# A second staging tile for the weight preloads of a two-layer transformer kernel

### What is the reference?

```python
xn = _layernorm(x)
x = x + _L0_attn_ref(xn, Wq, Wkv, Wk, Wv, Wo, q_g, k_g) \
      + _L0_ffn_ref(xn, router_prob, ..., q_w, k_w, v_w, o_w, ...)
xn = _layernorm(x)
x = x + _L1_attn_ref(xn, w_q, w_k, w_v, w_o) \
      + _L1_ffn_ref(xn, W_r, W_k, W_v, mu_r, mu_k)
```

### What was edited?

`_cast_load` takes an optional second stage tile with a semaphore of its own. Chunks go to the two tiles by turns, and the load of a chunk waits for the cast that last read its tile; the first two loads wait for all of VectorE's work issued before the call. Twelve preloads pass a second tile: wq (two halves, 128x512 chunks), wkv (128x128), wosel, q, k, v and ow of the first layer, wq1 and wo1 (128x1024), wk1 and wv1 (128x256). The two small ones, wk and wv of one chunk each, keep one. The load of Epair, which now uses a semaphore that a preload may also use, gets a wait for all VectorE work before it, and the mask loads stand behind Epair.

```diff
-def _cast_load(b, es, name, dram_ap, rows, cols, stage, slot=6, scale=None):
+def _cast_load(b, es, name, dram_ap, rows, cols, stage, slot=6, scale=None,
+               stage2=None, slot2=7):
     n = rows // 128
     out = b.sb(name + "_b", [128, n * cols], BF16, es)
+    stages = [stage, stage2] if stage2 is not None else [stage]
+    slots = [slot, slot2] if stage2 is not None else [slot]
+    castc = [b.cnt["ve"]] * len(stages)
     for c in range(n):
-        ld = b.ld(lambda e, c=c: e.dma_start(
-            out=stage[:, 0:cols], in_=dram_ap[128 * c:128 * c + 128, :]),
-            waits=[("ve", b.cnt["ve"])], slot=slot)
+        sb_ = c % len(stages)
+        stg = stages[sb_]
+        ld = b.ld(lambda e, c=c, stg=stg: e.dma_start(
+            out=stg[:, 0:cols], in_=dram_ap[128 * c:128 * c + 128, :]),
+            waits=[("ve", castc[sb_])], slot=slots[sb_])
         if scale is None:
-            b.ve(lambda e, c=c: e.tensor_copy(out[:, cols * c:cols * c + cols],
-                                              stage[:, 0:cols]),
-                 waits=[ld], inc="ve")
+            castc[sb_] = b.ve(lambda e, c=c, stg=stg: e.tensor_copy(
+                out[:, cols * c:cols * c + cols], stg[:, 0:cols]),
+                waits=[ld], inc="ve")
...
     stage = b.sb("l0a_stage", [128, 512], F32, esQ)
+    stageB = b.sb("l0a_stageB", [128, 512], F32, esQ)
...
-    wkv_b = _cast_load(b, esQ, "l0a_wkv", caps["wkv"], 1024, 128, stage)
+    wkv_b = _cast_load(b, esQ, "l0a_wkv", caps["wkv"], 1024, 128, stage,
+                       stage2=stageB)
...
-    lE = b.ld(lambda e: e.dma_start(out=Epair[:], in_=caps["Epair"][:]), slot=7)
+    lE = b.ld(lambda e: e.dma_start(out=Epair[:], in_=caps["Epair"][:]),
+              waits=[("ve", b.cnt["ve"])], slot=7)
```

More of the change, by code:

```diff
@@ L223, in emit_ln_xnT @@
     es.close()
-def _cast_load(b, es, name, dram_ap, rows, cols, stage, slot=6, scale=None):
+def _cast_load(b, es, name, dram_ap, rows, cols, stage, slot=6, scale=None,
+               stage2=None, slot2=7):
     n = rows // 128
     out = b.sb(name + "_b", [128, n * cols], BF16, es)
+    stages = [stage, stage2] if stage2 is not None else [stage]
+    slots = [slot, slot2] if stage2 is not None else [slot]
+    castc = [b.cnt["ve"]] * len(stages)
     for c in range(n):
-        ld = b.ld(lambda e, c=c: e.dma_start(
-            out=stage[:, 0:cols], in_=dram_ap[128 * c:128 * c + 128, :]),
-            waits=[("ve", b.cnt["ve"])], slot=slot)
+        sb_ = c % len(stages)
[3 more added lines that the diff above has]
+            waits=[("ve", castc[sb_])], slot=slots[sb_])
         if scale is None:
-            b.ve(lambda e, c=c: e.tensor_copy(out[:, cols * c:cols * c + cols],
-                                              stage[:, 0:cols]),
-                 waits=[ld], inc="ve")
-        else:
[L239 to L242, removed]
+            castc[sb_] = b.ve(lambda e, c=c, stg=stg: e.tensor_copy(
+                out[:, cols * c:cols * c + cols], stg[:, 0:cols]),
+                waits=[ld], inc="ve")
+        else:
+            castc[sb_] = b.ve(lambda e, c=c, stg=stg: e.tensor_scalar(
+                out[:, cols * c:cols * c + cols], stg[:, 0:cols], scale, None,
+                OP.mult),
+                waits=[ld], inc="ve")
     return out
@@ L313, in emit_l0a @@
         wq_b = _cast_load(b, esQ, f"l0a_wq{half}",
-                          caps["wq"][:, 512 * half:512 * half + 512], 1024, 512, stage)
+                          caps["wq"][:, 512 * half:512 * half + 512], 1024, 512, stage,
+                          stage2=stageB)
         ve_tail = b.cnt["ve"]
@@ L571, in emit_l0a @@
     stage3 = b.sb("l0a_stage3", [128, 1024], F32, esO)
-    wo_b = _cast_load(b, esO, "l0a_wo", caps["wosel"], 1024, 1024, stage3)
+    stage3B = b.sb("l0a_stage3B", [128, 1024], F32, esO)
+    wo_b = _cast_load(b, esO, "l0a_wo", caps["wosel"], 1024, 1024, stage3,
+                      stage2=stage3B)
     PO = b.ps("l0a_PO", [128, 1024], F32, esO)
@@ L709, in qk_pass @@
         stage = b.sb(f"l0f_stage_{which}", [128, 1024], F32, esP)
-        wT_b = _cast_load(b, esP, f"l0f_{which}w", wT_dram, 1024, 1024, stage)
+        stageB = b.sb(f"l0f_stageB_{which}", [128, 1024], F32, esP)
+        wT_b = _cast_load(b, esP, f"l0f_{which}w", wT_dram, 1024, 1024, stage,
+                          stage2=stageB)
         bia = b.sb(f"l0f_{which}b", [128, 8], F32, esP)
@@ L770, in emit_l0ffn @@
     stageV = b.sb("l0f_stageV", [128, 1024], F32, esV)
-    vwT_b = _cast_load(b, esV, "l0f_vw", caps["vwT"], 1024, 1024, stageV)
+    stageVB = b.sb("l0f_stageVB", [128, 1024], F32, esV)
+    vwT_b = _cast_load(b, esV, "l0f_vw", caps["vwT"], 1024, 1024, stageV,
+                       stage2=stageVB)
     vb1024 = b.sb("l0f_vb1024", [1, 1024], F32, esV)
@@ L951, in emit_l0ffn @@
     stage4 = b.sb("l0f_stage4", [128, 1024], F32, esO)
-    owT_b = _cast_load(b, esO, "l0f_ow", caps["owT"], 1024, 1024, stage4)
+    stage4B = b.sb("l0f_stage4B", [128, 1024], F32, esO)
+    owT_b = _cast_load(b, esO, "l0f_ow", caps["owT"], 1024, 1024, stage4,
+                       stage2=stage4B)
     ob = b.sb("l0f_ob", [128, 8], F32, esO)
@@ L1113, in emit_l1a @@
     stage = b.sb("l1_stage", [128, 1024], F32, esP)
+    stageB = b.sb("l1_stageB", [128, 1024], F32, esP)
     cos4 = b.sb("l1_cos4", [128, T], F32, esP)
@@ L1117, in emit_l1a @@
     ls = b.ld(lambda e: e.dma_start(out=sin4[:], in_=caps["sin4"][:]), slot=1)
-    wq1_b = _cast_load(b, esP, "l1_wq", caps["wq1"], 1024, 1024, stage)
-    wk1_b = _cast_load(b, esP, "l1_wk", caps["wk1"], 1024, 256, stage)
-    wv1_b = _cast_load(b, esP, "l1_wv", caps["wv1"], 1024, 256, stage)
+    wq1_b = _cast_load(b, esP, "l1_wq", caps["wq1"], 1024, 1024, stage,
+                       stage2=stageB)
+    wk1_b = _cast_load(b, esP, "l1_wk", caps["wk1"], 1024, 256, stage,
+                       stage2=stageB)
+    wv1_b = _cast_load(b, esP, "l1_wv", caps["wv1"], 1024, 256, stage,
+                       stage2=stageB)
     P1m = []
@@ L1371, in emit_l1a @@
     stage3 = b.sb("l1_stage3", [128, 1024], F32, esO)
-    wo1_b = _cast_load(b, esO, "l1_wo", caps["wo1"], 1024, 1024, stage3)
+    stage3B = b.sb("l1_stage3B", [128, 1024], F32, esO)
+    wo1_b = _cast_load(b, esO, "l1_wo", caps["wo1"], 1024, 1024, stage3,
+                       stage2=stage3B)
     PO = b.ps("l1_PO", [128, 1024], F32, esO)
```

### Where does the old version spend its time?

The page is one execution under the profiler, slowest core; times in us unless marked ns, Lnnn a source line. Parts: engine busy times, 40 slices in busy tenths (PEclk is TensorE's granted clock), DMA queues, the critical chain, the costliest instruction groups (busy, mean ns, idle before and its releaser), DMA issues.

```text
span 15832.0 us, 129533 instructions; the slowest of 8 cores (15806.8 to 15832.0 us)
## 1 busy us (share of the span) xinstructions
PE 10115.2 (64%) x31892; PEld 2794.6 (18%) x32166; DVE 4262.3 (27%) x6881; ACT 4762.9 (30%) x4360; POOL 243.9 (2%) x456
## 2 busy tenths in 40 slices
PE   1321677777633568888830344888888888887466
PEld 0100122122210012222210011212112111111122
DVE  4446322222244431111124223111111111111254
ACT  0000455555000024444400000455555555552000
POOL 0000000000000000000000000000000000000000
PEclk9555555555556678888855555555555555555676
DMA  1000000000011000000033100000000000000111
GB/s 48 6 3 2 2 1 1 1 1 1 38 44 39 34 26 14 11 14 11 8 111 131 45 10 6 3 3 2 3 3 3 2 3 3 2 3 23 68 64 59
DMA packets 113302, 335.26 MB, mean 21 GB/s; under 512 B 17082, under 2 KB 37115, under 8 KB 111358
## 3 DMA queue, kind: packets, MB, share of 16 engines
q1 hardware_dynamic: 74752, 201.59, 3.8%
q0 software_dynamic: 37888, 125.37, 2.1%
HBM read 201.56 MB, written 125.34 MB: 21 GB/s over the span
## 4 chain that ended last, share of the span: by engine, by line
PE 59%; DVE 22%; issue 8%; DMA 7%; ACT 3%; DVEq 1%; SPq 0%; ACTq 0%; POOLq 0%; POOL 0%; PEldq 0%; another core or an unknown queue 0%
PE l_PS L1328 9%; PE l_PAV L1303 7%; PE l_PSM L1312 7%; PE l0a_PAV L509 5%; PE l0a_PS L528 4%; PE l0f_PSM L893 3%; PE l0f_PS L911 3%; PE l0f_PAV L882 3%; PE l0a_PQ L322 1%; DVE l0a_recip L560 1%; DVE l_recip L1360 1%; DVE l0f_rrow L937 1%; DMA as_f<-f 1%; PE l0a_PO L587 1%; PE l_PO L1385 1%
## 5 line engine op out<-in xcount | busy, mean ns | idle before, releaser
L1337 ACT ACTIVATE l_PT<-l_PS,l_cb 128x1024 bf16<-128x1024 f32 x2048 | 2281.5, 1114 | 2174.1 <-PE l_PS L1328 2168.2
L1328 PE MATMUL l_PS<-l_qw,l_kT 64*128 64x512 bf16 x4096 | 1630.3, 591 | 6.0 <-DMA l_qw<-qT1f 6.0
L534 ACT ACTIVATE l0a_PTexp<-l0a_PS,l0a_cb 128x1024 bf16<-128x1024 f32 x1152 | 1284.5, 1115 | 1142.7 <-PE l0a_PS L528 1132.4
L1303 PE MATMUL l_PAV<-l_PT,l_V 128*64 128x512 bf16 x4096 | 1309.0, 633 | 413.5 <-DVE l_PAV L1292 388.7
L920 ACT ACTIVATE l0f_PT<-l0f_PS,l0f_cb 128x1536 bf16<-128x1536 f32 (+1 forms) x704 | 1057.9, 1503 | 1127.7 <-PE l0f_PS L911 1025.5
L1312 PE MATMUL l_PSM<-l_PT,cs_onescol_bf 128*1 128x512 bf16 x4096 | 1209.0, 586 | 0.0
L509 PE MATMUL l0a_PAV<-l0a_PTexp,l0a_V 128*33 128x512 bf16 x2304 | 851.8, 585 | 535.3 <-DVE l0a_PAV L498 298.9
L1347 DVE COPY l_pavc<-l_PAV 128x512 f32<-128x512 f32 x64 | 44.3, 692 | 3695.9 <-PE l_PSM L1312 3695.9
L528 PE MATMUL l0a_PS<-l0a_qT_all,l0a_kT_all 32*128 32x512 bf16 x2304 | 912.3, 591 | 2.3 <-POOLq L98 2.3
L911 PE MATMUL l0f_PS<-l0f_qw,l0f_kTh 128*128 128x512 bf16 x1961 | 638.1, 443 | 22.9 <-DMA l0f_kTh<-kT0f 10.3
L882 PE MATMUL l0f_PAV<-l0f_PT,l0f_V 128*128 128x512 bf16 x2013 | 585.0, 398 | 51.7 <-ACT l0f_PT L920 48.3
(11 more groups left out here) (273 smaller groups left out, 8996.9 us busy)
## 6 DMA issues: line engine op xcount, KB each, us to landing
ln_x_x<-x SPq DMA_DIRECT2D x32, 512.0 KB, 3.2
a<-l0a_obuf POOLq DMA_DIRECT2D x32, 512.0 KB, 4.5
x<-x SPq DMA_DIRECT2D x32, 512.0 KB, 3.2
f<-l0f_zbuf POOLq DMA_DIRECT2D x32, 512.0 KB, 26.7
as_x<-x SPq DMA_DIRECT2D x32, 512.0 KB, 3.3
as_a<-a SPq DMA_DIRECT2D x32, 512.0 KB, 4.2
as_f<-f SPq DMA_DIRECT2D x32, 512.0 KB
x<-as_x1f POOLq DMA_DIRECT2D x32, 512.0 KB, 2.9
```

Of the source, the lines that this page charges most:

```text
L534: exp_t = b.act(lambda e, bb=bb: e.activation(PT[:, 1024 * bb:1024 * bb + 1024], PS[:, 1024 * bb:1024 * bb + 1024], AF.Exp, bias=cb[:], sc ...
L1303: b.pe(lambda e, kt=kt, g=g, ii=ii, bb=bb, last=last: e.matmul(PAV[64 * ii:64 * ii + 64, :], V1[:, 256 * kt + 64 * g:256 * kt + 64 * g + 6 ...
L1328: pe_s = b.pe(lambda e, kt=kt, v=v, ii=ii, bb=bb, qb_=qb_: e.matmul(PS[:, 1024 * bb + 512 * ii:1024 * bb + 512 * ii + 512], kT64[v][64 * i ...
L1337: exp_t = b.act(lambda e, bb=bb: e.activation(PT[:, 1024 * bb:1024 * bb + 1024], PS[:, 1024 * bb:1024 * bb + 1024], AF.Exp, bias=cb[:], sc ...
```

### What were the times without the change?

| | |
|---|---|
| time, median of 2 runs | 15826.13 us |
| profiled execution, its own time | 15833.55 us |
| its span, slowest core | 15832.0 us |
| spans of the 8 cores | 15806.8 to 15832.0 us |
| mean granted TensorE clock | 0.594 to 0.595 |
| PE busy (matmuls) | 10115.2 us, 64% |
| ACT busy | 4762.9 us, 30% |
| DVE busy | 4262.3 us, 27% |
| chain that ended last | PE 59%, DVE 22%, issue 8%, DMA 7%, ACT 3% |

### What was expected?

The prediction took one long chain of stages with barriers, TensorE bound in most, to set the end. Preload savings of 118 us, minus 6 and about 5, gave net 107 off 15826: 15719 us, range 15680 to 15775.

### Did it help?

Faster: a run takes 0.73% less time than it did.

| | time, median | against the kernel before |
|---|---|---|
| before, timed beside it | 15830.45 us (8 runs) | |
| after | 15711.12 us (15708.22 to 15725.36, 9 runs) | ratio 0.9927, interval [0.9916, 0.9937] |

The kernel became 119 us faster, 0.7%; the interval is 100 to 133 us. The profiled execution took 15721.22 us.

The account below looks back on a forecast made before the run.

Parts of the forecast that it names:

- Nothing runs beside a preload, so what it loses the end loses: Twelve weight preloads: TensorE idles for a DMA round trip per chunk, so time saved there shortens the whole kernel.
- Seven wide preloads at 10.2 us each, 71 in all: wosel, q, k, v, ow, wq1, wo1: from 29.0 us, first to last cast, to the existing two-tile loop's 18.8.
- Half off for the narrow ones, 47 us: Narrow preloads, latency more than bytes: 8 us off wkv, 18 off wk1 and wv1 together, 21 off wq.
- The 21 for wq: Two halves of the 512-wide wq preload, steps of about 3.2 us: half off, giving 21 us.
- The first chunk lands later, minus 6: Each preload's first chunk gains nothing and may land a little later beside a second load: minus 6 us.
- Epair behind the memsets, minus 5: Before the first mask product: Epair, then the masks, land behind eight memsets, about 5 us lost once.
- The other side, a lower granted clock because TensorE rests less: Strongest counter-case, on TensorE's 10115 busy us: 1% would cost 101 us, 2% would end near 15820 to 15830.

Follow-up runs that it names:

- the five changed kernels: Against the kernel before: the change itself 0.9927; it with one load in flight 1.0005, Epair's load freed 0.9918, a third tile 0.9896, second tile for wide preloads only 0.995.

### Why was the prediction right?

The forecast was 15719 us, 107 us less; measured were 15711 us, 119 less. The main cause is that the load of a weight chunk no longer waits for the cast of the chunk before: the DMA round trips of the preloads, during which TensorE has nothing to do, overlap. From first to last cast the preloads lost 133 us in all (8-core means of the two traces), a wait that the change added in the first attention took back 8, and with the load order made serial again, all else of the change kept, the kernel took as long as before (ratio 1.0005 [0.9995, 1.0014]).

- **Nothing runs beside a preload, so what it loses the end loses.** Right. TensorE stood 42.5 us for the last cast of wosel (the first attention's output weight) before and 30.6 us after, and the stage behind lasted 820 to 825 us in every kernel that was run. With the second tile only in the seven wide preloads, the kernel was 85 us faster than before (interval 55 to 103); their spans had lost 86, less 7.7 for the added wait.
- **Seven wide preloads at 10.2 us each, 71 in all, by the step of the kernel's own two-tile loop.** Right in kind, too small: they lost 85 us, 12.2 each. The loop in the last stage takes 18.0 to 18.3 us (8-core means of its three weights), and the row read was one core's 18.8; the preloads came to 17.3, and why they are nearly 1 us quicker than that loop stays open. And 29.0 us for one tile was one core's wosel, where the mean of all seven on 8 cores is 29.5. This is the largest error of size, 14 us.
- **Half off for the narrow ones, 47 us.** Right: they lost 21.2 (wq), 8.1 (wkv), 9.3 and 9.4 (wk1 and wv1), 48 together. The 21 for wq had no working of its own: half of 14 steps of 3.2 us would be 22. A 64 KB chunk of wkv took 2.2 us a step with 0.23 us of cast in it, so nearly all was waiting that two loads share. The Trainium skill, "DMA: Bandwidth & Descriptors", section "Anatomy of one DMA", puts a fixed 2.0 us on each DMA (fitted for those that GpSimd issues) and bytes over 436 GB/s on top. The traces come near it for loads issued by SyncE: 2.0 us a step without the cast at 64 KB, where an estimate by the Trainium skill's figures is 2.15, and 3.4 us from issue to cast at 512 KB, where the estimate is 3.2.
- **The first chunk lands later, minus 6.** Right in kind, far too large. As means of the 8 cores wosel's first chunk was cast 4.06 us after its issue, against 3.38 before, those of q, k and v 0.2 to 0.3 us later than before, and those of ow, wo1 and wkv no later than by 0.03: about 1 us for these seven together. What the second load does to the chunks behind is in the step already.
- **Epair behind the memsets, minus 5.** The mechanism was right, the size was 7.8 us as a mean of the cores; on the slowest VectorE stood 8.75 us where it had stood 0.48. The prediction gave the 5 no working. Epair is a small constant whose load now waits for eight VectorE memsets. In the trace after, Epair is issued at 1582.80, the masks wait for it until 1584.67, and VectorE goes on at 1591.46: two round trips one behind the other. With Epair's load freed the 8.75 went back to 0.48.
- **The other side, a lower granted clock because TensorE rests less.** The prediction's sum for it was wrong: 1% of TensorE's 10115 busy us would end near 15820, but 2% near 15921, and not at 15820 to 15830. It did not come: the mean granted clock of the cores was 0.594 to 0.595 before and 0.593 to 0.595 after, and 0.591 to 0.597 when the preloads were serial again. The preloads are some 300 of 15800 us.

The sum by the traces, 133.4 less 7.8, is 125.6 us, 18.6 more than the forecast 107: 14.4 from the wide preloads, 1.0 from the narrow ones, 6 from the first chunks (which the spans leave out), less 2.8 for the added wait. The 119 us by the clock are 7 less than that sum, inside the interval (100 to 133), and their cause stays open.

### What carries over to other kernels?

A loop that loads into one tile and casts out of it cost the full round trip of a DMA per chunk here, at each size from 64 to 512 KB: with a chunk of 64 KB the step was 2.2 us, of which 0.23 was work, and with 512 KB 4.2, of which 0.69 was. Count such loops' steps where a barrier leaves nothing beside them, take the step of a two-tile loop from the same trace (from all cores, not one), and the gain is steps times difference; that sum, less the added wait, met the time of each of the five changed kernels within 8 us. A semaphore shared with a loop may force a wait on a load elsewhere, here some 8 us; with a free semaphore the wait was gone from the trace.

### What did the runs show of the hardware?

The round of a 512 KB load and its cast, step times loads in flight, was 4.22 us with one load in flight, 2 x 2.47 = 4.9 with two and 3 x 1.86 = 5.6 with three. In bytes over time that is 124, 212 and 282 GB/s (524288 bytes a step) on each core, with 8 cores running the same kernel: each further load helped, and each less than the one before. In wosel's preload the DMA engines of the slowest core were busy 37% of the time before and 59% after, by the windows view (window, length, busy time of PE, PEld, DVE, ACT and POOL, granted clock, DMA share, GB/s), so two loads don't fill them. Before:

```profile
4016.70:4049.70 33.00, 0.00 (x0) 0.00 (x0) 5.52 (x8) 0.00 (x0) 0.00 (x0) 0.50 0.37 127
```

After:

```profile
3993.80:4015.00 21.20, 0.00 (x0) 0.00 (x0) 5.55 (x8) 0.00 (x0) 0.00 (x0) 0.50 0.59 198
```

Where the stretch of a load comes from, the core's own queue or the memory that cores share, was not tried: no run had fewer cores, and the traces, whose times start anew on each core, don't show how far the loads of the 8 cores coincide.
